# ScalarE copies q ahead of attention's output, and TensorE computes the first pair's transposed scores ahead of the output's transposes

## The diff under test

On ScalarE the copy of q (`add_maxima`) now stands ahead of the copy of the output, and the output's copy no longer waits for the transposed maxima by itself. On TensorE the first pair of transposed scores of unit c now stands ahead of the transposes of the output of unit c - 2; the second pair stays behind them. VectorE is as it was.

```diff
@@ ScalarE, step(p, c)
+                add_maxima(p, c)
                 if is_unit(c - 1):
                     v = c - 1
                     reach(act, "pv_done", 8, p, v + 1)
                     reach(act, "oT_done", 8, p, v - 1)
-                    if is_unit(c + 1):
-                        reach(act, "mT_done", 8, p, c + 2)
                     nc.scalar.copy(o_sb[:, v % 2, :], ps_o).then_inc(S["o_done"], 1)
-                add_maxima(p, c)
@@ TensorE, step(p, c)
+                if is_unit(c):
+                    reach(pe, "q2_done", 8, p, c + 1)
+                    scores_t(p, c, 0)
                 if is_unit(c - 2):
                     v = c - 2
                     reach(pe, "o_done", 8, p, v + 1)
...
                     ins.then_inc(S["oT_done"], 1)
-                if is_unit(c):
-                    reach(pe, "q2_done", 8, p, c + 1)
-                    scores_t(p, c, 0)
                 if is_unit(c):
                     scores_t(p, c, 1)
```

## What the kernel has to compute

```python
x = x + tanh(g_xattn) * xattn(layernorm(x), ctx)      # 16 x 64 x 256 tokens
# xattn, 8 heads of 8 channels, 256 positions:
q, k, v = proj(x1, Wq, bq), proj(x2, Wk, bk), proj(x2, Wv, bv)
scores = einsum('bhqd,bhkd->bhqk', q, k) / sqrt(8)
out = einsum('bhqk,bhkd->bhqd', softmax(scores), v)
# then the gated experts, top 2 of 8
x = x + tanh(g_ffn) * experts(layernorm(x))
```

## The kernel as it stood

| | |
|---|---|
| Time, median of 3 runs | 348.52 us (348.25 to 348.96) |
| Profiled execution, its time | 348.24 us |
| Profiled execution, its span | 346.3 us |
| TensorE matmul busy | 316.9 us (92%) |
| VectorE busy | 197.3 us (57%) |
| ScalarE busy | 143.7 us (41%) |
| VectorE busy, 100 to 120 us | 17.63 of 20 us |
| ScalarE busy, 100 to 120 us | 14.61 of 20 us |
| TensorE matmul busy, 100 to 120 us | 20.00 of 20 us |

### Its profile

How to read it: one execution, slowest core, us unless ns; L and a number is a source line. 1 busy time by engine, 2 the same in 40 slices (tenths; PEclk the granted TensorE clock), 3 DMA queues, 4 the chain that set the end, 5 groups by cost and what they waited for, 6 DMA issues and landing times. The chain is left out here.

```text
span 346.3 us, 6859 instructions
## 1 busy us (share of the span) xinstructions
PE 316.9 (92%) x2448; PEld 252.6 (73%) x2448; DVE 197.3 (57%) x565; ACT 143.7 (41%) x268; POOL 116.2 (34%) x174
## 2 busy tenths in 40 slices
PE   2658999999999999999976999999999999999991
PEld 2347877887887788788654777787878787878770
DVE  4758888798888988889847223232323232323230
ACT  1516777776776777677565110101010101010100
POOL 6000020230533526067487371422222223231522
PEclk9959999999999999999999899999999999999998
DMA  7474776665464645542108411313121313130611
GB/s 218 134 240 132 226 220 195 167 199 152 138 190 152 202 138 178 154 116 62 45 32 274 142 34 38 34 39 32 40 32 39 32 38 33 38 33 4 154 35 35
DMA packets 27080, 38.05 MB, mean 110 GB/s; under 512 B 7088, under 2 KB 22162, under 8 KB 27024
## 3 DMA queue, kind: packets, MB, share of 16 engines
q1 hardware_dynamic: 23152, 32.85, 31.9%
q0 software_dynamic: 3888, 4.70, 7.8%
HBM read 25.52 MB, written 9.00 MB: 100 GB/s over the span
## 5 line engine op out<-in xcount | busy, mean ns | idle before, releaser
L769 DVE TENSOR_REDUCE mraw<-bank 128x2 f32<-128x512 f32 x128 | 83.9, 672 | 9.2 <-PE bank L1058 8.8
L1058 PE MATMUL bank<-kz,qs 128*128 128x256 f32 x256 | 59.7, 329 | 8.6 <-DMA kz<-ks 6.0
L634 ACT ACTIVATE work_a<-ps_st 128x1024 f32<-128x1024 f32 x64 | 63.1, 1025 | 4.2 <-PE ps_st L1067 4.2
L541 POOL DMA_INDIRECT acc_dram<-work_a,cg x21 | 31.1, 1482 | 84.5 <-DVE work_a L1005 70.0
L1058 PEld LDWEIGHTS bank<-kz,qs 128*128 128x128 f32 x256 | 41.0, 194 | 17.8 <-issue 4.8
L1266 PE MATMUL ps_st<-work_a,w_sb 128*128 128x288 f32 x192 | 50.5, 406 | 0.0
L1266 PEld LDWEIGHTS ps_st<-work_a,w_sb 128*128 128x128 f32 x192 | 36.5, 190 | 10.1
L1266 PE MATMUL bank<-work_a,w_sb 128*128 128x288 f32 x160 | 42.8, 407 | 0.0
L1067 PE MATMUL ps_st<-q,kz 128*128 128x256 f32 x256 | 37.8, 290 | 0.0
L1266 PEld LDWEIGHTS bank<-work_a,w_sb 128*128 128x128 f32 x160 | 30.3, 190 | 8.3 <-DVE work_a L982 0.4
L1074 PE MATMUL ps_x<-work_a,work_b 128*32 128x256 f32 x496 | 35.9, 388 | 0.0
(11 more groups left out here) (165 smaller groups left out, 452.5 us busy)
## 6 DMA issues: line engine op xcount, KB each, us to landing
w_sb<-in_wts SPq DMA_DIRECT2D x28, 544.0 KB
kz<-ks SPq DMA_DIRECT2D x128, 32.0 KB, 1.9
xs_dram<-zero SPq DMA_DIRECT2D x8, 288.0 KB, 3.4
work_a<-xs_dram SPq DMA_DIRECT2D x8, 288.0 KB, 3.0
w_sb<-in_wts SPq DMA_DIRECT2D x1, 2176.0 KB, 10.2
acc_dram<-x_sb SPq DMA_DIRECT2D x8, 128.0 KB, 4.0
x_sb<-in_xin SPq DMA_DIRECT2D x1, 896.0 KB, 8.4
xt<-in_xt SPq DMA_DIRECT2D x7, 128.0 KB
```

The source lines that it names most:

```text
L541: nc.gpsimd.indirect_dma_start(out=acc_dram, out_offset=bass.IndirectOffsetOnAxis(ap=cg[0:many, m, 0:1], axis=0), in_=ys[0:many, m, :], in ...
L634: nc.scalar.activation(es[:, c % 2, 2 * pair:2 * pair + 2, :, :].rearrange("p h k q -> p (h k q)"), ps_st[:, 2 * pair:2 * pair + 2, :].rea ...
L769: V.tensor_reduce(mraw[:, v % 2, h, :], turn_bank(v, h)[:].rearrange("p (k f) -> p k f", k=2), AX, ALU.max).then_inc(S["max_done"], 1)
L1058: ins = mm(turn_bank(v, h)[:, qc * L:(qc + 1) * L], lhsT=qs[:, v % 4, qc * P:(qc + 1) * P], rhs=kz[:, v % 4, h, :], start=True, stop=True)
```

## Measured

Change in run time: +3.1%.

The changed kernel took 359.41 us (median of 4 runs, 358.69 to 360.83), against 348.74 us for the kernel before measured beside it: a ratio of 1.0314, 95% interval 1.0286 to 1.0342, or 10.7 us more. The forecast of 353.5 us had the direction and less than half of the size.

A forecast was written before the change was run, and what follows sets the result against it. TensorE was taken to set the pace in the middle of attention. Stalls of +6.3 us less about 1.3 us given back at the phase's ends made net +5.0 us, so 353.5 us, range 348.4 to 356.5.

The forecast's parts named there:

- The main cause: Mid-attention: output's transposes 0.50 us later delay VectorE's reciprocal, then the second maximum, so TensorE stands for that maximum's bank.
- The stall per step: Attention: 21 of 28 steps with both an output and later scores stall TensorE, 0.3 us on average, +6.3 us.
- the 0.37 us: Plain attention step: second maximum ends at 109.29 instead of 108.79, past a slack of 0.13 us, so TensorE stands.
- value projections shield their step: Attention steps with value projections, one in four, put enough work in between to avoid the stall.
- The ends of the phase: Outside attention's middle: four waits of the transposes for the q copy, 2.6 us in all; about 1.3 us comes back.
- The step that failed: Behind attention: the experts wait for attention, so its net +5.0 us reaches the end, giving 353.5 us.

## Review

### Why the prediction was right in direction and too small

**The main cause, forecast and shown.** Of the 10.8 us by which the span grew, 6.64 us lie in attention, where TensorE stands for VectorE's maxima, and 4.19 us behind it, where a large load holds up the last tokens' rows. For the first part the prediction said that VectorE, which works in a fixed order, would wait for the output's transposes 0.50 us longer, finish the next unit's second maximum later, and so hold TensorE back at the scores that need that maximum's PSUM bank. That is what happened: in 24 steps of steady attention TensorE's weight loads waited 18 times for such a maximum, 6.8 us in all, where they had not waited once, and these steps took 127.63 us in place of 120.55. With the whole change kept and only the second maximum put ahead of the reciprocal on VectorE, the 24 steps took 120.32 us and the kernel 348.82 us, against 359.41 with the change. The swap of the two copies on ScalarE alone left the 24 steps at 120.53 us (348.51 us in all), and TensorE's new order alone made them 127.60 us.

**The stall per step, mis-sized.** The prediction put 0.3 us on each of 21 stalling steps, 6.3 us in all. The count was right: over the whole span the weight loads waited for a maximum 25 times in place of 4, that is 21 times more. The size was not: these waits took 11.2 us in place of 3.2, or 8.0 / 21 = 0.38 us each, about the 0.37 us that the prediction had worked out for a plain step before it shaved that for steps in which VectorE is late already. Those steps grew too, by 0.33 us (4.60 to 4.93). That value projections shield their step was right: those stayed at 5.94 us.

**The ends of the phase, about as forecast.** The prediction took back 1.3 us, half of what TensorE's transposes had waited for q. All four of those waits came behind the 24 steps, and from the transposed maxima of unit 28 to the last ones it took 12.37 us before and 12.14 after, a gain of only 0.23 us. But two of the new stalls stand in that stretch:

```profile
176.12 0.30 PEld L1056 LDWEIGHTS bank<-kz,qs 128*128 128x128 f32 x2 [0.36 <-DVE mraw L767]
...
180.39 0.30 PEld L1056 LDWEIGHTS bank<-kz,qs 128*128 128x128 f32 x2 [0.35 <-DVE mraw L767]
```

Without them some 0.9 us would have come back there (0.23 + 0.71, an estimate), and with the second maximum first the stretch took 11.57 us. Over all of attention, 8.0 us of new stalls and an end 6.64 us later leave about 1.4 us that the phase gave back, by subtraction. So attention's part was 6.64 us against the forecast 5.0 because the stall was put too low.

**The step that failed.** The prediction said that the net of attention "reaches the end" because the experts wait for attention, as if what lies between were of fixed length. It was not: the last row scatters landed later (the wait grew from 2.44 to 5.48 us) and TensorE paid 0.93 us more from there to the end. With 0.22 us at the turning of the first rows these are 4.2 us, a term that the prediction put at nothing; without them the time would have been 355.2 us by this sum, inside the range that ended at 356.5. The cause of the late landing is the load of the last expert's weights, issued about then: with that load moved behind the first expert's rows the changed kernel took 355.40 us, and the kernel before, with the same move, 348.32 us as ever. The change moved that load across a neighbour: it went out 0.03 us ahead of the third of four small scatters of codes that GpSimd issues there, where it had gone 0.63 us behind it. Two shifts make up these 0.66 us. The load is released by the last transposed scores; it was issued 2.84 us after the last transposed maxima in the kernel before and 2.48 us after them with the change, 0.36 us sooner. That scatter came 2.21 us after the same maxima in the kernel before and 2.51 us with the change, 0.30 us later. Neither alone would have reversed the order. Held back by 0.41 us (2.89 us after the last transposed maxima), behind that scatter again, the rows were waited for 3.27 us and the changed kernel took 356.46 us. That this order decides is inferred from six traces: the rows were waited for 2.4 to 3.3 us in the four with the load behind that scatter, the held-back one among them, and 5.4 to 5.5 us in the two with it ahead. The mechanism within the DMA queues was not seen.

**The 0.93 us at the end are a loss to the clock less a wait that fell away.** TensorE fills the wait for the rows with dummy products, and then runs out of them. Busy time by stretch after the change (columns: length, busy us of PE, PEld, DVE, ACT and POOL with counts, the granted clock, the DMA's share, GB/s):

```profile
194.00:196.00 2.00, 0.30 (x12) 0.33 (x13) 1.76 (x11) 1.31 (x2) 1.39 (x3) 0.78 1.03 416
196.00:198.00 2.00, 2.00 (x15) 1.64 (x13) 1.52 (x10) 0.97 (x3) 1.69 (x2) 0.50 1.08 283
...
204.00:206.00 2.00, 0.41 (x2) 0.01 (x1) 0.00 (x0) 0.00 (x0) 0.00 (x0) 1.00 0.31 87
206.00:208.00 2.00, 0.83 (x8) 0.81 (x9) 0.07 (x1) 0.00 (x0) 0.61 (x1) 1.00 0.18 60
208.00:210.00 2.00, 1.98 (x7) 1.26 (x6) 0.75 (x2) 0.00 (x0) 1.39 (x3) 0.69 0.41 122
210.00:212.00 2.00, 2.00 (x6) 1.43 (x5) 0.43 (x1) 0.40 (x1) 1.70 (x2) 0.50 0.11 27
```

After TensorE stood for most of 204 to 208 us, the first expert's products began at half the full clock, at 1.2 GHz in place of 2.4 (granted clocks of 0.50 and 1.00). Their weight loads, before and then after:

```profile
198.93 0.78 PEld L1266 LDWEIGHTS bank<-work_a,w_sb 128*128 128x128 f32 x4 [0.42 <-DVE work_a L982]
199.77 1.89 PEld L1266 LDWEIGHTS ps_st<-work_a,w_sb 128*128 128x128 f32 x8
```

```profile
208.80 1.46 PEld L1264 LDWEIGHTS bank<-work_a,w_sb 128*128 128x128 f32 x4 [0.42 <-DVE work_a L980]
210.41 2.77 PEld L1264 LDWEIGHTS ps_st<-work_a,w_sb 128*128 128x128 f32 x8
```

From the turning of the first rows to that of the next ones it took 12.17 us before and 13.81 after, 1.64 us more. With the last weights loaded later, or held back behind the code scatter, the changed kernel took 12.17 us here too; with the second maximum first, where the rows were late, it took 13.57. Behind that, 0.84 us came back, which leaves 0.80 of the 0.93 us: in the kernel before TensorE's loads stood that long for VectorE, which waited for the first expert's codes, and in the changed kernel they did not:

```profile
PEld ps_qk L1284 <- DVE work_a L1005: 0.8, 1, 0.8
```

The Trainium skill, "TensorE: Matmul & The Clock Gate", in "Part 1: The HAM clock gate", says that the throttled clock is the default state and that activity releases it; the trace agrees (0.50 from 210 to 212 us, after the idle stretch, and 0.96 from 212 to 214 us, with TensorE busy again).

### What to carry to other kernels

When an instruction moves later on one engine, look at what stands behind its reader in that engine's fixed order: here 0.5 us on TensorE's transposes cost TensorE itself 0.39 us a step, because a maximum that it needs stood behind VectorE's reading of them. Compare the slack at each such hand-over with the delay, step kind by step kind, and don't shave the result without a row that shows why. And don't add a phase's loss to the end one for one where transfers are released by that phase: check which of them the change moves past each other.

### What the runs showed of the hardware that was not expected

A load of 2,176 KB issued 0.03 us ahead of a small indirect scatter in place of 0.63 us behind it went with 14.6 us to landing in place of 10.2. It started slower (the DMA engines moved 35 GB/s from 190 to 192 us after, 2.1 us behind its issue, and 259 GB/s from 184 to 186 us before, 2.4 us behind it), ran as fast in its middle (416 GB/s from 194 to 196 us after, 419 GB/s from 188 to 190 us before), and was slower again at its end, where the row scatters come beside it: 283 GB/s from 196 to 198 us and 233 GB/s from 198 to 200 us after, with the DMA engines busy throughout (shares of 1.08 and 1.03), against 379 GB/s at 0.99 from 190 to 192 us before. The scatters' queue moved 0.17 MB in 45.4% of the engines' time from 198 to 200 us after, and 0.40 MB in 49.6% from 190 to 192 us before: the same bytes held the engines more than twice as long. What held them is not known. Two kernels with the load ahead had it so, four with it behind had 10.2 to 11.6 us. Within one kernel the time spread over 347.14 to 351.25 us where the load went out 0.24 us ahead of that scatter; that some of these runs had the landing in time is only argued, as one was traced.
